# Second attention of a two-layer block: how its probabilities are split into fp16 parts and turned, and the order of its products

### What is the reference?

```python
def _L1_attn_ref(hidden_states, w_qkv, b_qkv, w_out, b_out):
    scaling = jnp.sqrt(jnp.asarray(Hc, hidden_states.dtype))
    qkv = jnp.einsum('bsh,oh->bso', hidden_states, w_qkv) + b_qkv
    q, k, v = jnp.split(qkv, 3, axis=-1)
    scores = jnp.einsum('bqh,bkh->bqk', q, k) / scaling
    probs = jax.nn.softmax(scores, axis=-1)
    context = jnp.einsum('bqk,bkh->bqh', probs, v)
    out = jnp.einsum('bsh,oh->bso', context, w_out) + b_out
    return out
...
h = _layernorm(x, axis=-1) * (1 + ca) + sa
x = x + ga * _L1_attn_ref(h, ...)
h = _layernorm(x, axis=-1) * (1 + cb) + sb
x = x + gb * _L1_ffn_ref(h, ...)
```

### What was edited?

The probabilities are no longer normalised on GpSimd in float32 and turned on TensorE. ScalarE writes the high part of each tile from the exponential (a copy scaled by the inverse row sum), VectorE the low part (one multiply and subtract), and SyncE turns both parts of a tile with one transposing DMA (128 by 1024 fp16) into `turned1`. The reciprocal is made for each tile, in two instructions. TensorE's step becomes: scores of three tiles of batch i, context of batch i-1, score of the fourth tile, output of batch i-1, whose two halves of the contraction are run apart so that the first can start on one context tile. The output projection uses banks 4 and 5 except in the last batch. `turned1` has one buffer: the DMAs of batch i wait for the context of batch i-1. The loops are written out. In the last step VectorE's `ln3.normalise` stands behind the low parts of the last context, no longer ahead of them.

```diff
--- before.py
+++ after.py
@@ -1364,8 +1364,7 @@
 
     t3 = layout(T3)
     prob1 = t3("prob1", [P, TB, S], F32)
-    pt1_hi = t3("pt1_hi", [P, TB, S], F16)
-    pt1_lo = t3("pt1_lo", [P, TB, S], F16)
+    turned1 = t3("turned1", [P, TB, 2 * TB, P], F16)
     ctx1_hi = t3("ctx1_hi", [P, KT, S], F16)
     ctx1_lo = t3("ctx1_lo", [P, KT, S], F16)
     osum1 = t3("osum1", [P, TB, D], F32)
@@ -1383,6 +1382,7 @@
     xq4 = [n4(f"xq4_{i}", [P, TB, D], F32) for i in range(2)]
     tq4 = [n4(f"tq4_{i}", [P, KT, S], F32) for i in range(2)]
     assert n4.pos[0] <= DEC
+    parts1 = layout(NEXT + 2 * TB * D * 4)("parts1", [P, TB, 2 * S], F16)
     ln3 = LayerNorm("ln3", xq4, tq4, bank[4:6], 1, CB, SB)
     s_bc3, s_pmm, s_phi, s_plo = (k.sem(n) for n in ("bias1_cols", "proj1_mm", "proj1_hi", "proj1_lo"))
 
@@ -1887,158 +1887,208 @@
             with v.Fori(2, B) as b:
                 projections(b)
 
-    (s_sc1, s_mn1, s_mb1, s_ex1, s_iv1, s_nm1, s_tn1, s_th1, s_tl1, s_cm1, s_ch1, s_cl1, s_om1, s_or1, s_xa1,
-     s_gb1) = (
-        k.sem(n) for n in ("scored1", "min1", "min1_scaled", "exp1", "inverse1", "normalised1", "turned1",
-                           "pt1_hi_done", "pt1_lo_done", "ctx1_mm", "ctx1_hi_done", "ctx1_lo_done", "out1_mm",
-                           "out1_read", "x1_added", "gate_bout"))
+    (s_sc1, s_mn1, s_mb1, s_ex1, s_iv1, s_th1, s_tl1, s_cm1, s_ch1, s_cl1, s_om1, s_or1, s_xa1, s_gb1) = (
+        k.sem(n) for n in ("scored1", "min1", "min1_scaled", "exp1", "inverse1", "prob1_hi_done", "prob1_lo_done",
+                           "ctx1_mm", "ctx1_hi_done", "ctx1_lo_done", "out1_mm", "out1_read", "x1_added",
+                           "gate_bout"))
+    s_tn1 = [k.sem(f"prob1_turned{t}") for t in range(TB)]
     SCALE1 = 1.0 / (WS * WS * D ** 0.5)
 
-    TURNS = ((2, 0), (3, 1), (0, 4), (1, 5))
-
-    def run1(e, step):
-
-        step(0, first=True, last=False)
-        with e.Fori(1, B) as i:
-            step(i, first=False, last=False)
-        step(B, first=False, last=True)
+    def out1_bank(i, q):
+        return bank[(4 if i < B - 1 else 2) + q]
+
+    def turned1_part(part, j):
+        whole = turned1[:, 0, part * TB + j, :]
+        return bass.AP(tensor=whole.tensor, offset=whole.offset, ap=[whole.ap[0], [2 * TB * P, TB], [1, P]])
 
     with nc.Block() as block:
+        @block.sync
+        def _(sp):
+            for i in range(B):
+                for t in range(TB):
+                    sp.wait_ge(s_tl1, TB * i + t + 1)
+                    if i and t == 0:
+                        sp.wait_ge(s_cm1, KT * i)
+                    sp.dma_start_transpose(turned1[:, t, :, :], parts1[:, t, :]).then_inc(s_tn1[t], 16)
+
         @block.gpsimd
         def _(g):
             for b in range(B):
                 g.tensor_tensor(gbo[:, b, :], gate[:, b * D:(b + 1) * D], boutb[:], ALU.mult).then_inc(s_gb1, 1)
             g.wait_ge(s_gb1, B)
-
-            def step(i, first, last):
-                if not last:
-                    wait_apart(g, s_iv1, i + 1, s_passed)
-                    for t in range(TB):
-                        g.tensor_scalar(prob1[:, t, :], prob1[:, t, :], sinv1[:, t:t + 1], PS, ALU.mult, ALU.mult
-                                        ).then_inc(s_nm1, 1)
-                if last:
+            for i in range(B):
+                for t in range(TB):
+                    xt = x[:, TB * i + t, :]
+                    g.tensor_tensor(xt, xt, gbo[:, i, :], ALU.add).then_inc(s_xa1, 1)
+                if i == B - 1:
                     ln3.inverse(g, 0)
-                if not first:
-                    for t in range(TB):
-                        xt = x[:, TB * (i - 1) + t, :]
-                        g.tensor_tensor(xt, xt, gbo[:, i - 1, :], ALU.add).then_inc(s_xa1, 1)
-                if not first and not last:
-                    g.wait_ge(s_xa1, 5 * i - 1)
-                    wait_apart(g, s_or1, 2 * i + 2, s_passed)
-                    xb = x[:, ds(TB * (i - 1), TB), :]
+                else:
+                    g.wait_ge(s_xa1, 5 * i + TB)
+                    g.wait_ge(s_or1, 2 * i + 2)
+                    xb = x[:, TB * i:TB * (i + 1), :]
                     g.tensor_tensor(xb, xb, osum1[:], ALU.add).then_inc(s_xa1, 1)
-            run1(g, step)
             ln3.split_lo(g, 0)
 
         @block.scalar
         def _(act):
             act.preload_act_table(ACT.Exp)
 
-            def step(i, first, last):
-                if not last:
-                    for t in range(TB):
-                        act.wait_ge(s_mb1, TB * i + t + 1)
-                        act.activation(prob1[:, t, :], bank[t][:, :], ACT.Exp, bias=sminb[:, t:t + 1],
-                                       scale=-SCALE1, accum_out=ssum1[:, t:t + 1]).then_inc(s_ex1, 1)
-                if not first:
-                    for c in range(KT):
-                        act.wait_ge(s_cm1, KT * (i - 1) + c + 1)
-                        act.activation(ctx1_hi[:, c, :], bank[6 + c][:, :], ACT.Identity,
-                                       bias=bcol1[:, 2 * KT + c:2 * KT + c + 1]).then_inc(s_ch1, 1)
-                if last:
-                    ln3.scalar(act, 0)
-                if not last:
-                    for n, (j, bk) in enumerate(TURNS):
-                        act.wait_ge(s_tn1, TB * i + n + 1)
-                        act.activation(pt1_hi[:, j, :], bank[bk][:, :], ACT.Copy).then_inc(s_th1, 1)
-            run1(act, step)
+            def exp_of(i, t):
+                act.wait_ge(s_mb1, TB * i + t + 1)
+                if i:
+                    act.wait_ge(s_tl1, TB * (i - 1) + t + 1)
+                act.activation(prob1[:, t, :], bank[t][:, :], ACT.Exp, bias=sminb[:, t:t + 1],
+                               scale=-SCALE1, accum_out=ssum1[:, t:t + 1]).then_inc(s_ex1, 1)
+
+            def prob_hi(i, t):
+                act.wait_ge(s_iv1, 2 * (TB * i + t) + 2)
+                if i:
+                    act.wait_ge(s_tn1[t], 16 * i)
+                act.activation(parts1[:, t, 0:S], prob1[:, t, :], ACT.Copy, scale=sinv1[:, t:t + 1]
+                               ).then_inc(s_th1, 1)
+
+            def ctx_hi(i, c):
+                act.wait_ge(s_cm1, KT * i + c + 1)
+                act.activation(ctx1_hi[:, c, :], bank[6 + c][:, :], ACT.Identity,
+                               bias=bcol1[:, 2 * KT + c:2 * KT + c + 1]).then_inc(s_ch1, 1)
+
+            for i in range(B + 1):
+                if i < B:
+                    exp_of(i, 0)
+                    exp_of(i, 1)
+                    prob_hi(i, 0)
+                    exp_of(i, 2)
+                    prob_hi(i, 1)
+                if i:
+                    ctx_hi(i - 1, 0)
+                if i < B:
+                    prob_hi(i, 2)
+                if i:
+                    ctx_hi(i - 1, 1)
+                if i < B:
+                    exp_of(i, 3)
+                    prob_hi(i, 3)
+            ln3.scalar(act, 0)
 
         @block.vector
         def _(v):
-            v.sem_inc(s_or1, 2)
-            def step(i, first, last):
-                if not last:
-                    for t in range(TB):
-                        v.wait_ge(s_sc1, TB * i + t + 1)
-                        v.tensor_reduce(smin1[:, t:t + 1], bank[t][:, :], AX.X, ALU.min).then_inc(s_mn1, 1)
-                        v.wait_ge(s_mn1, TB * i + t + 1)
-                        v.tensor_scalar(sminb[:, t:t + 1], smin1[:, t:t + 1], SCALE1, None, ALU.mult
-                                        ).then_inc(s_mb1, 1)
-                    v.wait_ge(s_ex1, TB * i + TB)
-                    v.reciprocal(sinv1[:], ssum1[:]).then_inc(s_iv1, 1)
-                if last:
+            def least(i, t):
+                v.wait_ge(s_sc1, TB * i + t + 1)
+                if i:
+                    v.wait_ge(s_ex1, TB * (i - 1) + t + 1)
+                v.tensor_reduce(smin1[:, t:t + 1], bank[t][:, :], AX.X, ALU.min).then_inc(s_mn1, 1)
+                v.wait_ge(s_mn1, TB * i + t + 1)
+                v.tensor_scalar(sminb[:, t:t + 1], smin1[:, t:t + 1], SCALE1, None, ALU.mult).then_inc(s_mb1, 1)
+
+            def inverse(i, t):
+                n = 2 * (TB * i + t)
+                v.wait_ge(s_ex1, TB * i + t + 1)
+                v.tensor_scalar(ssum1[:, t:t + 1], ssum1[:, t:t + 1], 1.0 / PS, None, ALU.mult).then_inc(s_iv1, 1)
+                v.wait_ge(s_iv1, n + 1)
+                v.reciprocal(sinv1[:, t:t + 1], ssum1[:, t:t + 1]).then_inc(s_iv1, 1)
+
+            def prob_lo(i, t):
+                v.wait_ge(s_th1, TB * i + t + 1)
+                v.scalar_tensor_tensor(parts1[:, t, S:2 * S], prob1[:, t, :], sinv1[:, t:t + 1], parts1[:, t, 0:S],
+                                       ALU.mult, ALU.subtract).then_inc(s_tl1, 1)
+
+            def ctx_lo(i, c):
+                v.wait_ge(s_ch1, KT * i + c + 1)
+                v.scalar_tensor_tensor(ctx1_lo[:, c, :], bank[6 + c][:, :], bcol1[:, 2 * KT + c:2 * KT + c + 1],
```

(142 more changed lines are left out.)

### Where does the old version spend its time?

The page is one execution under the profiler, slowest core; times in us unless marked ns, Lnnn a source line. Parts: engine busy times, 40 slices in busy tenths (PEclk is TensorE's granted clock), DMA queues, the critical chain, the costliest instruction groups (busy, mean ns, idle before and its releaser), DMA issues. The chain is left out here.

```text
span 990.1 us, 17150 instructions
## 1 busy us (share of the span) xinstructions
PE 908.8 (92%) x5553; PEld 530.8 (54%) x5553; DVE 751.7 (76%) x1799; ACT 597.0 (60%) x1396; POOL 648.3 (65%) x809
## 2 busy tenths in 40 slices
PE   6998999999999999999999985979994979959998
PEld 4664555655655655555555552544552545634555
DVE  6778998898898889888898888555888845683222
ACT  4788878868868877787676872473331544424220
POOL 2668889989999999998898882213525323546221
PEclk9899999999999999999999998989996989989999
DMA  8455556534443344544354462101860000000001
GB/s 337 145 127 139 137 103 140 108 66 79 80 81 76 73 71 76 81 80 76 59 81 78 79 164 66 74 0 33 176 117 1 1 0 1 0 22 1 22 21 42
DMA packets 206664, 77.12 MB, mean 78 GB/s; under 512 B 198724, under 2 KB 198904, under 8 KB 205944
## 3 DMA queue, kind: packets, MB, share of 16 engines
q1 hardware_dynamic: 206584, 76.14, 35.5%
HBM read 25.74 MB, written 2.12 MB: 28 GB/s over the span
## 5 line engine op out<-in xcount | busy, mean ns | idle before, releaser
L767 POOL TENSOR_TENSOR parts<-prob,parts 128x512 f16<-128x512 f32 (+3 forms) x256 | 247.0, 984 | 10.5 <-ACT parts L854 0.3
L761 POOL TENSOR_SCALAR prob<-prob,sinv 128x512 f32<-128x512 f32 (+3 forms) x256 | 154.7, 604 | 66.5 <-DVE sinv L1063 46.2
L863 ACT ACTIVATE prob<-prob,smin 128x512 f32<-128x512 f32 (+3 forms) x256 | 140.5, 550 | 49.6 <-DVE smin L1044 49.5
L854 ACT ACTIVATE parts<-prob 128x512 f16<-128x512 f32 (+3 forms) x256 | 119.9, 468 | 57.1 <-POOL prob L761 50.1
L1044 DVE CUSTOM_DVE_ANT_0 prob<-bank,alibi 128x512 f32<-128x512 f32 (+3 forms) x256 | 111.0, 486 | 16.9 <-PE bank L99 11.5
L1251 PE MATMUL bank<-turned,v_hi 128*128 128x128 f16 (+3 forms) x512 | 102.9, 301 | 7.5 <-DMA turned<-parts 7.5
L99 PE MATMUL bank<-hT_hi,wqk_hi 128*128 128x512 f16 x256 | 98.3, 384 | 0.4 <-DVE hT_lo L535 0.2
L99 PE MATMUL bank<-hT_lo,wqk_hi 128*128 128x512 f16 x256 | 98.1, 383 | 0.0
L99 PE MATMUL bank<-hT_hi,wqk_lo 128*128 128x512 f16 x256 | 98.0, 383 | 0.0
L1014 DVE TENSOR_SCALAR onehot<-idx,entry,lutb 128x1072 f16<-128x1072 f16 x120 | 83.3, 735 | 0.1
L99 PE MATMUL bank<-k_hi,q_hi 128*128 128x512 f16 (+3 forms) x256 | 74.2, 302 | 6.5 <-DVE q_lo L973 6.3
(11 more groups left out here) (295 smaller groups left out, 2406.7 us busy)
## 6 DMA issues: line engine op xcount, KB each, us to landing
stage<-in_wqk SPq DMA_DIRECT2D x8, 512.0 KB, 4.2
turned<-parts SPq DMA_TRANSPOSE x256, 2.9
idx<-in_idx SPq DMA_DIRECT2D x1, 2144.0 KB, 14.9
stage<-in_wv SPq DMA_DIRECT2D x4, 512.0 KB, 6.1
stage<-in_wo SPq DMA_DIRECT2D x4, 512.0 KB, 4.1
gate<-gate_rows SPq DMA_DIRECT2D x4, 512.0 KB, 4.0
wmod<-in_wmod SPq DMA_DIRECT2D x3, 512.0 KB, 8.1
wmod<-in_wmod SPq DMA_DIRECT2D x1, 1536.0 KB, 8.0
```

The lines of the kernel that those rows point to most:

```text
L761: g.tensor_scalar(part, part, sinv[:, t:t + 1], PS, ALU.mult, ALU.mult).then_inc(s_norm, 1)
L767: g.tensor_tensor(prob_part(1, t), prob[:, SOFF[t]:SOFF[t] + (t + 1) * P], prob_part(0, t), ALU.subtract).then_inc(s_plo0, 1)
L854: act.activation(prob_part(0, t), prob[:, SOFF[t]:SOFF[t] + (t + 1) * P], ACT.Copy).then_inc(s_phi0, 1)
L863: act.activation(part, part, ACT.Exp, bias=smin[:, t:t + 1], scale=-1.0, accum_out=ssum[:, t:t + 1]).then_inc(s_exp, 1)
```

### What were the times without the change?

| what | value |
|---|---|
| median of three executions | 992.13 us (991.58 to 994.08) |
| the profiled execution, its own time | 991.84 us |
| span of the profiled execution | 990.1 us |
| TensorE busy | 908.8 us (92%) |
| VectorE busy | 751.7 us (76%) |
| ScalarE busy | 597.0 us (60%) |
| GpSimd busy | 648.3 us (65%) |
| first score product of the second attention starts | 802.75 us |
| first context product of the second attention starts | 822.22 us |
| first product of the stage behind it starts | 882.87 us |
| granted TensorE clock 811 to 814, 814 to 817, 817 to 820 us | 0.50, 0.50, 0.95 |

### Faster or slower?

About level: a run takes 0.47% more time than it did.

The changed kernel takes 997.38 us (median; 994.64 to 1000.02) where the kernel before, run beside it, takes 992.75 us (988.88 to 995.94). The ratio is 1.0047, with an interval of 1.0024 to 1.0070: slower by about 4.6 us.

What follows compares the result with a forecast made beforehand. The prediction took the fourth tile's chain to set the second attention's pace and the late layer norm its end: 4.5 - 1.4 = 3.1 us later, so 992.1 + 3.1 = 995.2 us. It predicted 995.0 us, range 988.5 to 999.5.

Steps and rivals of the forecast that it cites:

- The forecast of 995.0 us, slower by about 3 us: Whole kernel: the second attention's stage ends 3.1 us later, 992.1 + 3.1 = 995.2 us, predicted as 995.0; chance of slower 0.49.
- The first context near 14.75 us after the first score, not 19.5: Second attention, first batch: first context starts near 817.5 us, not 822.2, after 5.5 us of idle, at half clock costing 1.7.
- A pace of 13.8 us a batch: Second attention, steady batches: context 5.4, its high and low part 1.5, fourth tile's chain 6.6, 13.8 us with the rounding.
- The last context ready 1.5 us sooner than before: Second attention, last step: last context starts near 860.6 us, ready near 866, 1.5 us before the earlier 867.4.
- The layer norm 4.5 us later, less 1.4 us of low parts: Second attention's end, VectorE: layer norm starts near 867.4 us, not 862.9; 1.4 us of low parts behind it fall away.
- The other side: faster if the pace falls to TensorE's 13 us and the last context comes 5 us sooner: Second attention: quicker DMAs and hand-offs, batch at 13 us or less, clock up; kernel near 989 us, chance of faster 0.24.

### Why was the prediction right in its direction and its cause, and what in its size was luck?

**The main cause.** The second attention's last step ends through a layer norm on VectorE, and the change put that layer norm behind the low parts of the last context. It began 66.35 us after the first score product instead of 60.11, and the stage took 83.4 us instead of 80.1. With the layer norm put back in front, and all else of the change kept, the stage took 74.2 us and the kernel 0.9948 of the kernel before (0.9928 to 0.9967); with only this move made in the kernel before, the stage took 83.0 us and the kernel 1.0025 of it (1.0004 to 1.0046). Both runs moved GpSimd's power of the variances together with the layer norm. The turn by DMA with its reordered products is a gain of 5.9 us of stage (80.1 to 74.2), and the place of the layer norm turns it into a loss of 3.3.

**The forecast of 995.0 us, slower by about 3 us.** Measured: 997.38 us against 992.75 beside it, 4.6 us slower (0.24 to 0.70%). The direction held, and the time lay in the forecast range. The stage, where the whole forecast was placed, grew by 3.3 us where 3.1 was forecast.

**The first context near 14.75 us after the first score, not 19.5.** Measured 15.23. It waits for the chain of the fourth tile of 128 queries: minimum, exponential, inverse, high part, low part and transposing DMA. The chain was right in its steps and took 7.35 us (813.32 to 820.67) where 6.6 was forecast. The high part took 0.71 us where 0.65 was assumed. The DMA landed in 2.8 us (median of 16, 2.7 to 3.6) where 3.2 was taken from other DMAs of the same size, but from the end of the low part to the first product it was 3.8 us in the first batch and 3.0 in the others. Six us of idle brought half clock, as forecast: the granted clock was 0.50 from 817 to 823 us. It cost the first context 1.4 us to its second read (820.67 to 827.43, against 5.4 at full clock) where 1.7 was forecast. The Trainium skill, "TensorE: Matmul & The Clock Gate", Part 1, says that the default state is throttled and activity releases it; the trace agrees, with 0.50 behind the idle and 1.00 from 826 us on.

**A pace of 13.8 us a batch.** Measured 13.4 (835.46, 848.86, 862.28 us). The terms of the forecast (context 5.4, its high and low part 1.5, the chain 6.6) add up to 13.5, and the other 0.3 us a batch, put down to rounding, had no source. The chain of the fourth tile does set the pace: TensorE's idle ahead of the context is 0.3 us a batch, so its own work takes 13.1 us of the 13.4.

**The last context ready 1.5 us sooner than before.** This step missed. The context began 2.5 us sooner and was read 0.3 us later (64.97 against 64.68 us after the first score). The prediction applied the clock to the first context alone. In the last step there are no scores of a next batch to run, TensorE idles 4.2 us for the last turn, and about the first 5.5 us of the context run at 0.50 of the clock. With that gap filled by products the same context took 5.4 us to its second read instead of 8.1.

**The layer norm 4.5 us later, less 1.4 us of low parts.** The layer norm began 6.2 us later. Between its start and its modulation not 1.4 but 3.9 us fell away: the two low parts with their gap (1.3 us) and, which the prediction did not see, 2.5 us in which VectorE had been held up by GpSimd's additions. The eight normalising instructions took 4.32 us beside them and 2.84 us without them, and one small instruction of the statistics 1.22 us and 0.17. From the start of the modulation to the last addition it was 8.4 us instead of 7.5, 0.9 us more. A part of this is the clock: behind TensorE's wait for the layer norm it was 0.50 in both kernels, but in the kernel before it was back at 1.00 in the window 5.4 to 8.4 us behind the start of the modulation, and in the changed one it was still 0.68 in the window from 4.3 to 7.3. With only the layer norm moved in the kernel before this stretch took 8.1 us, so 0.6 to 0.7 us of it goes with the layer norm; what the other 0.3 us are is open. So 6.2 - 3.9 + 0.9 = 3.3 us, with the rounding.

**Why 3.3 came so near to 3.1 is luck.** The forecast left out 2.7 us of half clock in the last context and the 0.9 us behind the modulation, which made it too short by 3.6 us. It also left out the 2.5 us of contention and placed the start of the last context 1.0 us too late (57.85 us after the first score, measured 56.84), which made it too long by 3.5 us. These errors nearly cancelled.

**The other side: faster if the pace falls to TensorE's 13 us and the last context comes 5 us sooner.** The pace nearly did, but this would not have been enough. With the last context at full clock and the layer norm still late, the stage took 80.3 us, no shorter than before, and the kernel 0.9991 (0.9980 to 1.0002). With the layer norm early, the same full clock gained nothing (74.6 against 74.2 us). The layer norm's place decides, and the clock of the last context matters only when the layer norm waits for it.

### What carries over to other kernels?

When a step is sped up, look at what else stands on its last instance: a piece of the next stage can sit in a waiting engine's free time there, and moving it behind the step's last result puts it on the path. Here that cost 9.2 us of stage (74.2 to 83.4), more than the 5.9 us that the faster step had gained. A deeper overlap has no next batch to hide in at its end: look there for idle, and for the lower clock that it brings to the matmuls behind it. And time one stage by its own marks beside the total: here one profile's span moved 2.7 us in code that nobody had changed.

### What did the runs show of the hardware that was not expected?

**The clock comes back at different moments in unchanged code.** In the stage ahead of the second attention TensorE resumes from idle in both kernels. The windows of the kernel before:

```profile
766.00:769.00 3.00, 3.00 (x15) 1.41 (x14) 1.49 (x2) 1.53 (x3) 3.00 (x2) 0.98 0.00 0
...
785.00:788.00 3.00, 2.94 (x14) 1.47 (x15) 3.00 (x6) 0.73 (x2) 2.04 (x2) 1.00 0.00 0
```

and of the changed kernel:

```profile
766.00:769.00 3.00, 3.00 (x9) 1.05 (x7) 0.81 (x2) 1.09 (x2) 2.88 (x2) 0.52 0.00 0
...
785.00:788.00 3.00, 1.81 (x5) 0.79 (x6) 3.00 (x6) 0.75 (x2) 3.00 (x3) 0.66 0.00 0
```

Products of the same stretch run at 0.52 of full speed in one profile and at 0.98 in the other, and a wait of 1.8 to 1.9 us at about 785 us was followed by a lower clock in one and not in the other. Over the six profiles the first score product came between 801.17 and 805.67 us. From the product that ends TensorE's 3.7 us of idle near 762 us to the first score it was 39.3, 39.3 and 39.4 us in three profiles (the kernel before; the changed kernel with extra products ahead of the last context; this with the layer norm early too) and 42.5, 42.5 and 42.6 us in the other three (the kernel before with the layer norm late; the changed kernel with it early; the changed kernel). Both lengths occur with the turn on TensorE and with the turn by DMA, so these 3.2 us do not go with the edits, and they are as long as the difference between the two stages. The Trainium skill, "TensorE: Matmul & The Clock Gate", Part 1, says that one kernel differs from run to run in how many of its first matmuls stay slow; the traces of this shared code agree, later in the kernel as well. That this chance alone spreads the runs was not tested.

**GpSimd's additions hold up some of VectorE's fp32 instructions.** The eight instructions of line 286 take 4.33 us beside GpSimd's additions of 256 columns (864.29 to 867.22 us, with the layer norm early) and 2.84 us without them; one of them takes 405 to 415 ns in the changed kernel and up to 818 ns with the layer norm early. A tensor_tensor of four columns (line 349) takes 0.17 us alone and 1.16 to 1.22 us beside GpSimd's addition of 1024 columns, and in all three profiles where the two meet it ends 0.02 to 0.03 us behind that addition, as if it had waited for its end (865.51 against 865.48 us in the kernel before). The batch statistics, which have one input, take 1.40 us for four beside the same addition and without it. The Trainium skill, "GPSIMD Engine Reference", Specifications, says that GpSimd's interfaces to SBUF are shared with VectorE, with contention when VectorE's instruction runs in a two-port mode or has two SBUF inputs. The trace agrees for line 349, which has two SBUF inputs; in which mode line 286 runs, no trace here shows.
